# Side matmuls ahead of the delayed weighing in a six-round attention kernel

## The diff under test

In PE's attention loop the block that runs the side steps of a position moves ahead of the weighing. The order for tile n was scores n, weighing n-2, sides; it is now scores n, sides, weighing n-2. ScalarE, VectorE and GpSimd keep their programs, and so does the table of positions.

```diff
                             score(r, b, g, n, item)
                             late.append((r, b, g, n, w, item))
-                            if len(late) > 2:
-                                weigh(*late.pop(0))
+
                             if item is not None:
                                 w += 1
                                 for todo in PLACE[r, b].get(pos, []):
                                     side(*todo)
                                 pos += 1
+                            if len(late) > 2:
+                                weigh(*late.pop(0))
```

## The computation

```python
# round 0: conv attention on group-normalised x
w = softmax(einsum('bct,bcs->bts', q * scale, k * scale)); a = einsum('bts,bcs->bct', w, v)
x = x + proj(a) + sin(W @ coords + b)
# round 1: hashed attention on layernorm(x): scores of unequal buckets are set to 0
attn = softmax(where(same_bucket, q @ q.T * scale, 0)); x = x + attn @ v
# mixture of experts (8 experts, the best 2 weighed): silu(h1) * h2 @ W2
# rounds 2-4: Hopfield updates, round 5: read-out
for _ in range(3):
    q = softmax(q @ k.T / 4) @ k
out = softmax(q @ k.T / 4) @ v @ Wo + bo
# last mixture: per-expert 128x128 matrices, the best 2 weighed, gamma and beta folded in
```

## Baseline

| | value |
|---|---|
| median of 3 runs | 4484.61 us |
| profiled execution | 4486.84 us, span 4485.1 us, granted clock 0.983 |
| PE busy | 4253.7 us (95%) |
| ScalarE busy | 3228.2 us (72%) |
| VectorE busy | 2053.5 us (46%) |
| exponentials (L1000) | 3072 of 1033 ns; 636.8 us idle before them, 631.4 us of it until PE's scores |

### Its profile

The page is one execution under the profiler, slowest core; times in us unless marked ns, Lnnn a source line. Parts: engine busy times, 40 slices in busy tenths (PEclk is TensorE's granted clock), DMA queues, the critical chain, the costliest instruction groups (busy, mean ns, idle before and its releaser), DMA issues. The chain is left out here.

```text
span 4485.1 us, 173534 instructions
## 1 busy us (share of the span) xinstructions
PE 4253.7 (95%) x79113; PEld 2423.8 (54%) x79160; DVE 2053.5 (46%) x4484; ACT 3228.2 (72%) x3613; POOL 417.6 (9%) x692
## 2 busy tenths in 40 slices
PE   5999999999999999999999999999999999999996
PEld 2555555555554444444555566666666665555552
DVE  4655444555446566654444443222222233454445
ACT  2787878777884333324888899999999997666660
POOL 1111111100000000000111111100101000000000
PEclk7999999999999999999999999999999999999997
DMA  5433334222232223233333344333333332222210
GB/s 133 119 113 114 98 92 122 77 76 69 76 80 41 67 59 77 60 74 73 95 113 110 109 115 116 97 93 98 94 98 98 96 102 68 65 60 57 57 46 13
DMA packets 173173, 383.31 MB, mean 85 GB/s; under 512 B 35384, under 2 KB 37450, under 8 KB 171852
## 3 DMA queue, kind: packets, MB, share of 16 engines
q1 hardware_dynamic: 132748, 255.94, 21.2%
q0 software_dynamic: 39680, 116.17, 9.9%
HBM read 251.65 MB, written 95.16 MB: 77 GB/s over the span
## 5 line engine op out<-in xcount | busy, mean ns | idle before, releaser
L1000 ACT ACTIVATE ring<-scores 128x1024 f32<-128x1024 f32 x3072 | 2890.0, 1033 | 636.8 <-PE scores L845 631.4
L845 PE MATMUL scores<-ops 96*32 96x256 bf16 (+1 forms) x49152 | 1915.8, 276 | 84.5 <-ACT ring L1000 60.1
L862 PE MATMUL acc<-ring,vop 128*32 128x256 f32 x24576 | 1880.2, 381 | 2.1 <-issue 1.9
L845 PEld LDWEIGHTS scores<-ops 96*32 96x32 bf16 (+1 forms) x49152 | 1085.5, 96 | 1191.9 <-ACT ring L1000 920.3
L862 PEld LDWEIGHTS acc<-ring,vop 128*32 128x32 f32 x24576 | 717.9, 111 | 16.8 <-issue 3.2
L1403 DVE STREAM_TRANSPOSE tq<-acc 128x512 f32<-128x512 f32 x192 | 137.4, 716 | 905.1 <-PE acc L862 834.8
L1024 ACT ACTIVATE ring<-scores,spare 128x512 f32<-128x512 f32 x256 | 175.2, 688 | 493.1 <-PE scores L654 492.9
L654 PE MATMUL scores<-att,weights 128*128 128x512 f32 x1024 | 462.3, 594 | 6.8 <-DVE ring L1486 5.9
L654 PEld LDWEIGHTS scores<-att,weights 128*128 128x128 f32 x1024 | 192.3, 190 | 249.2 <-issue 239.5
L1486 DVE SCALAR_TENSOR_TENSOR ring<-scores,spare,ring 128x512 f32<-128x512 f32 x256 | 190.1, 750 | 282.9 <-ACT ring L1024 282.6
L567 POOL DMA_DIRECT2D att<-anorm x320 | 159.4, 504 | 1306.2 <-DVE anorm L1412 1302.9
(11 more groups left out here) (273 smaller groups left out, 2491.1 us busy)
## 6 DMA issues: line engine op xcount, KB each, us to landing
ops<-qp_scratch SPq DMA_DIRECT2D x672, 128.0 KB
ops<-kp_scratch SPq DMA_DIRECT2D x480, 128.0 KB
qp_scratch<-q_parts POOLq DMA_DIRECT2D x96, 384.0 KB, 3.9
ops<-gate_scratch SPq DMA_DIRECT2D x128, 256.0 KB
val_scratch<-vst POOLq DMA_DIRECT2D x96, 256.0 KB, 4.4
vop<-val_scratch SPq DMA_DIRECT2D x48, 512.0 KB, 3.5
vop<-ktok_scratch SPq DMA_DIRECT2D x48, 512.0 KB, 4.4
att<-anorm POOLq DMA_DIRECT2D x320, 64.0 KB, 2.8
```

The source lines that it names most:

```text
L845: ins = pe.matmul(into[c:c + 32, j * QW:(j + 1) * QW], k_op[g][0:K, j, kt * 128 + c:kt * 128 + c + 32], q_op[g][0:K, j, qq * QW:(qq + 1) * ...
L862: ins = pe.matmul(acc[hf][32 * j:32 * j + 2 * D, lo:lo + QW], v_op[g][:, kt, j, :], ring[:, w % RINGS, j * QW:(j + 1) * QW], start=(kt == ...
L1000: act.activation(vtile[:] if item is None else ring[:, w % RINGS, :], scores[n % 2][:], ACT.Exp, scale=ROUND_SCALE[r]).then_inc(probs_read ...
```

## A guess before measuring

ScalarE was taken to bound tiles without side work, PE the side-heavy stretches. Waits of at most 21 us, half hidden, left about 10 us of loss; the forecast was 4494 us, 80% range 4468 to 4525.

## On the chip

New time over old: 1.0157, so slower.

The changed kernel took 4555.69 us (median of 4 runs, 4546.57 to 4560.98), the kernel before in the same comparison 4486.0 us. The ratio is 1.0157 (95% interval 1.0143 to 1.017), about 70 us more. The profiled executions differ by 64.7 us in span (4485.1 to 4549.8 us).

The account below looks back on a forecast made before the run.

Parts of the forecast that it names:

- The direction: Whole kernel: slower by over 0.2% got 0.42, within 0.2% got 0.36, faster by over 0.2% got 0.22.
- the waits that it counted: Sides whose operand comes from a chain paced by ScalarE: 48 waits at 0.44 us, at most 21 us.
- ScalarE sets the pace: Attention rounds, where no side work falls due: exponentials take about 0.92 us per tile, PE about 0.87 us.
- the order of side and weighing does not matter: Between two scores on PE, operands there: scores, weighing, side sum the same as scores, side, weighing.
- The other side: PE's array, some 500 side steps: 0.05 us saved each, about 25 us, kernel at 4470 us; no separate chance.
- The price of one step: A side waiting on a chain paced by ScalarE: the weighing now stands behind the wait, 0.44 us each.
- The halving: The counted waits: half of at most 21 us should hide in a tile's slack, leaving about 10 us.
- All prices taken at the full clock: PE's times, such as 0.44 us per weighing, were used throughout with no fall of the clock.

## Looking back

### Why the prediction was wrong

The prediction said 4494 us with a range of 4468 to 4525; the kernel took 4555.69 us. The main cause is PE's clock: behind the moved gate matmuls it fell to half, which the prediction had nowhere. The direction was the likeliest one given, and not by luck alone: the waits that it counted cost about 20 us even at the full clock. The size was missed.

- *ScalarE sets the pace where no side (a small step between the tiles) falls due.* Held. Rounds 3 and 4 took 944.0 us before and 943.7 us after.
- *Where the side's operands are there, the order of side and weighing does not matter.* Held, to within some 12 us. A side starts 0.56 us after scores and 0.55 us after a weighing. With four kinds of waiting steps put back behind the weighing and over 400 other sides left ahead of it, round 1's images 1 to 7 took 582.1 us for 583.7, and the kernel 4494.65 us for 4482.22.
- *The other side: an array that passes faster from scores to a side, for 4470 us.* Fell, as these two starts are the same.
- *Some 48 waits at 0.44 us are 21 us at most, and half of that hides in the slack of a tile.* The mechanism was right: at a side that waits for a chain paced by ScalarE, the weighing used to fill the wait and now follows it. The price of one step was right too: of the 28 q, v projections that feed rounds 1 and 2, 26 cost 0.44 or 0.45 us each. The halving was wrong: at these 26 none of it hid. With the clock held up by filler matmuls, a gate that stands ahead cost 0.51 us on average; at the second gate of an image two blocks of weighing had filled the wait, not one. These 42 steps make about 20 us at the full clock.
- *All prices taken at the full clock.* This step failed, and it is the main cause. At the 14 gate matmuls of the first mixture, which wait for VectorE's layer norm, PE had been idle for at most 0.64 us; without the weighing in front it stood idle for 0.98 to 1.07 us, and another idle stretch of 1.09 us had ended only some 1.5 us before. At 12 of the 14 the granted clock then fell to half (0.50, the 1.2 GHz level), and PE's work took nearly twice as long while it lasted (one gate 1.87 us for 1.06, a tile's scores 1.08 us for 0.62). With these 14 steps alone ahead of the weighing the kernel took 4519.32 us against 4482.22, half of the loss for 14 of some 480 moves; with three filler matmuls in front of each of them, 4491.21 us. The filling changes neither the order nor the moment at which the gate can start, so the 28 us that it gave back are what the lower clock cost there.

The Trainium skill, page "TensorE: Matmul & The Clock Gate", section "What's actually happening", says that the matrix engine's clock has two states, 1.2 and 2.4 GHz, set by how busy the engine has been. The trace agrees: the granted clock went from 1.00 to 0.50 at such a gate, and the 16 score matmuls of a tile from 0.62 to 1.08 us. The same page of the Trainium skill, section "A second HAM failure mode: psum-queue depth-cycling", tells of a kernel whose short idle stretches between groups of matmuls made the clock swing. The trace agrees in kind: mean clock 0.95 over 625.1 us, with no idle stretch there over 1.1 us.

The loss of the profiled execution, 64.7 us, adds up so, to within 2 us. 39.5 us arose at the 14 gates: 14 times 0.51 us (7 us) is unhidden weighing, and the rest, some 32 us, is put down to the half clock; the filling measured 28 us of it, in a kernel with one fall fewer. 16 us arose at the 28 projections, some 3 us of that at two falls of the clock. 5 us are from round 5 and 3 us from behind it, where the clock also fell at other places than before and which no run took apart.

### What to carry to other kernels

Independent work that stands ahead of a matmul that waits is worth its own duration, as it fills the wait (0.45 us for a weighing here), and more where the clock falls without it. Before moving it, list the sides by what they wait for; a wait on another engine's chain that now shows as 0.5 us may double, and beside another idle stretch that can halve the clock for several tiles, as it did at 12 of 14 gates. Where no useful work is left, a few matmuls into unused PSUM inside the wait can be cheaper than the wait (28 us here for 42 of them).

### What the runs showed of the hardware that was not expected

The clock did not fall at each of the equal places. Of 14 gates in the changed kernel 12 saw a fall, with the gates alone moved 11 of 14. From the exponential of a gate's tile to the sixth behind it took 8.1 to 8.3 us where the clock stayed, 9.7 to 10.4 us where it fell for the shorter time and 10.9 to 11.3 us where it fell for longer.

In the kernel before, idle stretches of 1.10 us stood at the same 14 places ahead of the gate, and the clock stayed at 1.00 through all of them. The second idle stretch, 0.98 us or a little more instead of at most 0.64, was needed for the fall here: with matmuls in it the clock stayed at all 14 gates. But the pair was not enough. The 16 q and v projections stood behind the same pair, 1.09 and 0.98 us, and the clock fell at one of them only. What PE did next differed, 1.06 us of narrow matmuls (128x8) at a gate against wide ones (128x512, then 128x128) at a projection; five of the 12 falls, and the one at a projection, began up to 0.3 us before that work, the other seven up to 1.6 us behind its start. Whether the narrow matmuls make the difference, no run tested.
